# Seven block products for the FFN's first product, with parked w1 blocks, and a later request for the last eighth of w2

**Trace summary.** How to read it: one execution, slowest core, us unless ns; L and a number is a source line. 1 busy time by engine, 2 the same in 40 slices (tenths; PEclk the granted TensorE clock), 3 DMA queues, 4 the chain that set the end, 5 groups by cost and what they waited for, 6 DMA issues and landing times.

```text
span 1607.8 us, 23506 instructions; the slowest of 8 cores (1600.2 to 1607.8 us)
## 1 busy us (share of the span) xinstructions
PE 1582.3 (98%) x8484; PEld 785.1 (49%) x8484; DVE 544.1 (34%) x1495; ACT 386.4 (24%) x686; POOL 101.3 (6%) x109
## 2 busy tenths in 40 slices
PE   7999999999999999999989999999999999999998
PEld 5445445646555555555434444444444444444443
DVE  4544101201203041445553433424334334244342
ACT  2333331131221222223411403303124032131220
POOL 3322000101101010011000000000000000000000
PEclk9999999999999999999999999999999999999999
DMA  8932300835916141656964444534445344443421
GB/s 182 220 115 79 66 1 14 145 60 92 169 35 140 44 125 41 170 158 177 281 179 143 155 119 147 143 131 157 119 150 159 106 163 129 143 152 103 144 79 66
DMA packets 99329, 201.02 MB, mean 125 GB/s; under 512 B 41560, under 2 KB 41600, under 8 KB 97936
## 3 DMA queue, kind: packets, MB, share of 16 engines
q1 hardware_dynamic: 72656, 109.29, 22.8%
q10 hardware_dynamic: 18432, 67.12, 12.5%
q0 software_dynamic: 8128, 23.11, 10.2%
HBM read 172.20 MB, written 50.40 MB: 138 GB/s over the span
## 4 chain that ended last, share of the span: by engine, by line
PE 89%; DMA 7%; DVE 1%; SPq 1%; POOL 1%; issue 1%; POOLq 0%; ACT 0%; DVEq 0%; ACTq 0%
PE psC L423 16%; PE psB L465 12%; PE psA L465 12%; PE ptr L423 8%; PE psC L358 7%; PE psA L383 5%; PE psA L382 5%; PE psB L384 5%; PE psB L358 3%; PE psC L344 3%; PE ptr L358 3%; PE psB L305 2%; PE psA L305 2%; DMA xb<-x 2%; PE psC L329 2%; PE psB L344 2%
## 5 line engine op out<-in xcount | busy, mean ns | idle before, releaser
L423 PE MATMUL psC<-lt,wring 128*128 128x512 bf16 x1368 | 309.8, 379 | 1.8 <-DMA wring<-w_scr 1.8
L423 PEld LDWEIGHTS psC<-lt,wring 128*128 128x128 bf16 x1368 | 133.7, 98 | 163.1 <-issue 2.5
L865 ACT ACTIVATE hT<-psC,b1s 128x512 bf16<-128x512 f32 x171 | 117.4, 687 | 358.6 <-PE psC L423 358.6
L662 DVE TENSOR_TENSOR hT<-hT,gbc 128x512 bf16<-128x512 bf16 x256 | 106.4, 423 | 247.0 <-ACT hT L865 230.8
L382 PE MATMUL psA<-vK,pT 128*128 128x344 bf16 x528 | 163.3, 309 | 0.2 <-DVE pT L584 0.2
L383 PE MATMUL psA<-vK,pT 128*128 128x344 bf16 x528 | 163.0, 309 | 0.0
L384 PE MATMUL psB<-vK,pT 128*128 128x337 bf16 x528 | 162.0, 307 | 0.0
L423 PE MATMUL ptr<-lt,wring 128*128 128x512 bf16 x680 | 160.6, 379 | 0.0
L590 DVE RECIPROCAL small<-psB 128x1 f32<-128x1 f32 x32 | 5.4, 167 | 412.3 <-PE psB L384 412.3
L358 PE MATMUL psC<-qb,xT 128*128 128x512 bf16 (+1 forms) x576 | 126.8, 373 | 0.0
L465 PE MATMUL psA<-w2r,hT 128*128 128x512 bf16 x512 | 117.3, 383 | 0.0
(11 more groups left out here) (126 smaller groups left out, 1618.7 us busy)
## 6 DMA issues: line engine op xcount, KB each, us to landing
wring<-w_scr ACTq DMA_DIRECT2D x128, 512.0 KB, 3.7
xb<-x SPq DMA_DIRECT2D x64, 512.0 KB, 5.2
x_scr<-xb SPq DMA_DIRECT2D x32, 512.0 KB, 9.7
xo<-x_scr SPq DMA_DIRECT2D x64, 256.0 KB, 3.0
out<-xo SPq DMA_DIRECT2D x64, 256.0 KB, 2.4
w_scr<-w1s POOLq DMA_DIRECT2D x16, 512.0 KB, 12.2
ln_scr<-ln SPq DMA_DIRECT2D x32, 256.0 KB, 8.8
w2r<-w2s POOLq DMA_DIRECT2D x8, 1024.0 KB, 15.4
```

The costliest lines, as they stand in the source:

```text
L423: mm = pe.matmul(hb[hk % 3], wring[ws % SLOTS][:, kd, c:c + 128], lt[gx % 2][:, kd, :], start=(kd == 0), stop=(kd == KD - 1))
L662: v.tensor_tensor(hT[:, hc, :], hT[:, hc, :], gbc[:, hc // 4, :], ALU.mult).then_inc(e_gm, 1)
L865: s.activation(hT[:, hc, :], hb[hk % 3], AF.Gelu, bias=b1s[:, hc:hc + 1]).then_inc(e_ge, 1)
```

**Old kernel.**

| | before |
|---|---|
| median of 3 runs | 1613.41 us (1607.94 to 1614.34) |
| profiled execution | 1609.32 us |
| span of the slowest core in it | 1607.8 us (cores 1600.2 to 1607.8) |
| PE busy | 1582.3 us, 98% of the span |
| VectorE (DVE) busy | 544.1 us, 34% |
| ScalarE (ACT) busy | 386.4 us, 24% |
| DMA traffic | 201.02 MB, mean 125 GB/s |
| chain that ended last, share of PE | 89% |
| w2 eighth, issue to landing (median of 8) | 15.4 us |

**Computes.**

```python
x = x + attention(layernorm(x), Wq, Wk, Wv)      # causal, one head of width 1024
y = layernorm(x)
logits = cos(y, centroids) + y @ w_route.T       # 8 experts
gates = softmax over the two best of logits, 0 elsewhere
h = gelu(einsum('bsd,edh->bseh', y, w1) + b1)    # every expert, 512 hidden units each
expert_out = einsum('bseh,ehd->bsed', h, w2) + b2
x = x + einsum('bse,bsed->bsd', gates, expert_out)
```

**Modification.** The first product of groups 1 to 7 is formed with seven block products in place of eight. Per expert, the product has two halves of the contracted dimension, two halves of the hidden units and two halves of the tokens; each block product is eight matmuls of 128 by 128 weights on 256 columns. The sums of the w1 blocks are formed once by VectorE between the context tiles 9 to 16 (`w1_sums`) and kept in HBM; those of the layernormed tokens are formed once per group (`ln_sums`). Partial results are copied and added between the products by ScalarE (`seed`, `keep_u1`) and VectorE (`keep_u2`, `add22`, `add12`). GELU and gate then go by blocks of 256 tokens. The w1 blocks (56 per group, 256 KB each) are loaded on SyncE's queue into 23 places, some of them in memory that the group before is done with. The turned tokens of groups 1 to 7 share one buffer, loaded when the group before has finished its last block product, and the router of the next group goes behind the fourth output step. The first group keeps `hidden`. The last eighth of w2 is requested behind the last LN2 scaling, where it was requested within the last attention group (issued at 753.77 us of the span).

```diff
+RING = 8
+STREAM = [(1, 0), (6, 0), (2, 0), (1, 1), (7, 0), (5, 0), (6, 1), (4, 0), (2, 1), (3, 0), (7, 1)]
+for _k in range(2, NEXP):
+    STREAM += [(1, _k), (5, _k - 1), (4, _k - 1), (6, _k), (2, _k), (3, _k - 1), (7, _k)]
+STREAM += [(5, 7), (4, 7), (3, 7)]
+PRODUCTS = len(STREAM)
+F_BANK = (0, 2, 0, 2, 0, 2, 1, 2)
+SLOT = ([0, 1, 2, 3, 4, 5, 6, 7] + [8, 9, 10, 11] + [12, 13, 14, 15, 16, 17]
+        + [0, 1, 2, 3, 4, 5, 6, 7] + [18, 19, 20, 21, 22] + [0, 1, 2, 3, 4, 5, 6, 7]
+        + [16, 17] + [0, 1, 2, 3, 4, 5, 6, 7] + [0, 1, 2, 3, 4, 5, 6])
+UNIT_SLOTS = 23
+LOADED_LATE = (26, 19, 27, 20, 28, 21, 29, 22, 30, 23, 24, 25)
...
+            def product(gx, s, k):
+                i, kk = STREAM.index((s, k)), NEXP * (gx - 1) + k
+                pe.wait_ge(d_u[SLOT[i]], unit_landed(gx, i))
+                if s == 1:
+                    dst, mov = xb_[k % 2], lt[1][:, 0:4, 0:256]
+                    if k == 0:
+                        pe.wait_ge(d_lt[1], lt_landed(gx))
+                    if kk == 0:
+                        pe.wait_ge(e_ge, 32)
+                    if k == 1:
+                        pe.wait_ge(e_gTc, gx + 1)
+                    if kk >= 2:
+                        pe.wait_ge(e_q11, kk - 1)
+                elif s == 2:
+                    dst, mov = xb_[k % 2], lt[1][:, 4:8, 0:256]
+                    pe.wait_ge(e_dup, kk + 1)
+                elif s == 6:
+                    dst, mov = yb[k % 2], lts[:, 1]
+                    pe.wait_ge(e_dup, kk + 1)
+                    if k == 0:
+                        pe.wait_ge(e_lts, gx)
+                elif s == 7:
+                    dst, mov = yb[k % 2], lt[1][:, 0:4, 256:512]
+                    pe.wait_ge(e_su, kk + 1)
+                elif s == 4:
+                    dst, mov = yb[k % 2], lts[:, 2]
+                    pe.wait_ge(e_sw, kk + 1)
+                elif s == 5:
+                    dst, mov = po[(2 * gx + F_BANK[k]) % 4], lts[:, 0]
+                    if k < 2:
+                        pe.wait_ge(e_oe, READS * (2 * gx - 1) + 2 + 6 * k)
+                    else:
+                        pe.wait_ge(e_q12, kk - 1)
+                else:
+                    dst, mov = po[(2 * gx + F_BANK[k]) % 4], lt[1][:, 4:8, 256:512]
+                    pe.wait_ge(e_d22, kk + 1)
+                for j in range(2):
+                    for kd in range(4):
+                        mm = pe.matmul(dst[:, 256 * j:256 * j + 256],
+                                       wu[SLOT[i]][:, kd, 128 * j:128 * j + 128],
+                                       mov[:, kd, :],
+                                       start=(s in (1, 5) and j == 0 and kd == 0),
+                                       stop=(kd == 3), skip_group_check=True)
+                mm.then_inc(e_u, 1)
...
+            def last_products(gx):
+                done = NEXP * (gx - 1)
+                product(gx, 5, 7)
+                pe.wait_ge(e_q12, done + 5)
+                out_part(gx, 0, 0, 0, 8)
+                product(gx, 4, 7)
+                out_part(gx, 0, 0, 8, 14)
+                product(gx, 3, 7)
+                pe.wait_ge(e_q12, done + 7)
+                out_part(gx, 0, 1, 0, 14, opens=True)
+                out_part(gx, 0, 0, 14, 16)
+                pe.wait_ge(e_q12, done + 8)
+                pe.wait_ge(e_q22, done + 8)
+                out_bias(gx, 0, (0, 1)).then_inc(e_o, 1)
+                out_part(gx, 0, 1, 14, 16).then_inc(e_o, 1)
...
+            def hidden_products(gx):
+                product(gx, 6, 0)
+                product(gx, 2, 0)
+                product(gx, 1, 1)
+                product(gx, 7, 0)
+                product(gx, 5, 0)
+                product(gx, 6, 1)
+                product(gx, 4, 0)
+                product(gx, 2, 1)
+                product(gx, 3, 0)
+                product(gx, 7, 1)
+                for k in range(2, NEXP):
+                    product(gx, 1, k)
+                    product(gx, 5, k - 1)
+                    product(gx, 4, k - 1)
+                    product(gx, 6, k)
+                    product(gx, 2, k)
+                    product(gx, 3, k - 1)
+                    product(gx, 7, k)
...
+                if gx == 0:
+                    out_step(0, 0, 0)
+                    out_step(0, 0, 1)
+                else:
+                    hidden_products(gx)
+                    last_products(gx)
+                out_step(gx, 0, 2)
+                out_step(gx, 0, 3)
                 if gx + 1 < NG:
                     route(gx + 1)
-                for pr in range(2):
-                    for st in range(STEPS):
-                        out_step(gx, pr, st)
-                    if pr == 0 and gx + 1 < NG:
-                        turn_gates(gx + 1)
+                for st in range(4, STEPS):
+                    out_step(gx, 0, st)
+                if gx + 1 < NG:
+                    turn_gates(gx + 1)
+                for st in range(STEPS):
+                    if st == STEPS - 1 and gx + 1 < NG:
+                        product(gx + 1, 1, 0)
+                    out_step(gx, 1, st)
...
+            def keep_u2(gx, k):
+                kk = NEXP * (gx - 1) + k
+                v.wait_ge(e_u, place(gx, 7, k) + 1)
+                v.tensor_copy(swb[:], yb[k % 2]).then_inc(e_sw, 1)
+
+            def add22(gx, k):
+                kk = NEXP * (gx - 1) + k
+                v.wait_ge(e_sw, kk + 1)
+                v.wait_ge(e_u, place(gx, 5, k) + 1)
+                if kk >= 1:
+                    v.wait_ge(e_q22, kk)
+                v.tensor_tensor(po[(2 * gx + 3) % 4], po[(2 * gx + F_BANK[k]) % 4], swb[:],
+                                ALU.add).then_inc(e_d22, 1)
+
+            def add12(gx, k):
+                kk = NEXP * (gx - 1) + k
+                f = po[(2 * gx + F_BANK[k]) % 4]
+                v.wait_ge(e_su, kk + 1)
+                v.wait_ge(e_u, place(gx, 3, k) + 1)
+                v.tensor_tensor(f, f, sub[k % 2][:], ALU.add).then_inc(e_d12, 1)
...
+            def ln_sums(gx):
+                b11, b12 = lt[1][:, 0:4, 0:256], lt[1][:, 0:4, 256:512]
+                b21, b22 = lt[1][:, 4:8, 0:256], lt[1][:, 4:8, 256:512]
+                v.wait_ge(d_lt[1], lt_landed(gx))
+                v.wait_ge(e_rt, gx + 1)
+                if gx == 1:
+                    v.wait_ge(e_h, 32)
+                else:
+                    v.wait_ge(e_u, PRODUCTS * (gx - 1))
+                chain(v.tensor_tensor(lts[:, 0], b12, b11, ALU.subtract))
+                chain(v.tensor_tensor(lts[:, 1], b22, lts[:, 0], ALU.subtract))
+                v.tensor_tensor(lts[:, 2], b21, lts[:, 1], ALU.subtract)
+                v.tensor_tensor(b12, b22, b12, ALU.subtract).then_inc(e_lts, 1)
...
+            def w1_sums(e):
+                a11, a12 = w1r[:, 0, 0:4, :], w1r[:, 0, 4:8, :]
+                a21, a22 = w1r[:, 1, 0:4, :], w1r[:, 1, 4:8, :]
+                v.wait_ge(d_raw, 16 * (e + 1))
+                if e >= 1:
+                    v.wait_ge(d_ws, 16 * e)
+                chain(v.tensor_tensor(w1d[:, 0], a21, a22, ALU.add))
+                chain(v.tensor_tensor(w1d[:, 1], w1d[:, 0], a11, ALU.subtract))
+                v.tensor_tensor(w1d[:, 2], a11, a21, ALU.subtract)
+                v.tensor_tensor(w1d[:, 3], a12, w1d[:, 1], ALU.subtract).then_inc(e_ws, 1)
...
+                    gate11(gx, 0)
+                    keep_u2(gx, 0)
+                    add22(gx, 0)
+                    gate21(gx, 0)
+                    add12(gx, 0)
+                    for k in range(2, NEXP + 1):
+                        keep_u2(gx, k - 1)
+                        gate22(gx, k - 2)
+                        gate11(gx, k - 1)
+                        gate12(gx, k - 2)
+                        add22(gx, k - 1)
+                        token_sums(gx, 7 - (k - 2))
+                        gate21(gx, k - 1)
+                        add12(gx, k - 1)
+                    gate22(gx, 7)
+                    gate12(gx, 7)
+                    token_sums(gx, 0)
...
+            def seed(gx, k):
+                s.wait_ge(e_u, place(gx, 1, k) + 1)
+                s.copy(yb[k % 2], xb_[k % 2]).then_inc(e_dup, 1)
+
+            def keep_u1(gx, k):
+                kk = NEXP * (gx - 1) + k
+                s.wait_ge(e_u, place(gx, 6, k) + 1)
+                if k < 2:
+                    s.wait_ge(d_os[3 - k], 32 * gx)
+                if kk >= 2:
+                    s.wait_ge(e_d12, kk - 1)
+                s.copy(sub[k % 2][:], yb[k % 2]).then_inc(e_su, 1)
...
+            def gelu_block(k, half, th, src, done):
+                for j in range(2):
+                    hc = 4 * (7 - k) + 2 * half + j
+                    ge = s.activation(hT[:, hc, 256 * th:256 * th + 256],
+                                      src[:, 256 * j:256 * j + 256], AF.Gelu,
+                                      bias=b1s[:, hc:hc + 1])
+                ge.then_inc(done, 1)
...
+            for gx in range(1, NG):
```

(208 more changed lines are left out.)

123 lines of the change are left out of this document (88 added, 35 removed).

**After the run.** Run time went up by 1.4%.

The changed kernel takes 1633.25 us (median of 4 runs, 1631.16 to 1640.21) against 1613.88 us for the kernel before on the same chip: a ratio of 1.0138, 95% interval 1.0112 to 1.0165. It is slower by 1.4%; 1587 us had been predicted. The profiled execution took 1640.21 us, and the span of its slowest core is 1638.7 us.

A forecast was written before the change was run, and what follows sets the result against it. TensorE was taken to bound the kernel in the seven later FFN groups, where it never idles. From 1613.4 us, less 48.3 of products, plus 7 of waits and 15 for the w2 load: 1587 us, range 1571 to 1608.

The forecast's parts named there:

- the term for waits: In the seven later FFN groups: 1 us of waits allowed per group, 7 us in all, as the added work fits with little slack.
- ScalarE and VectorE beside TensorE: Per expert in the later FFN groups: ScalarE needs 4.7 us and VectorE 5.0 us, beside TensorE's 6.05 us.
- the rival mechanism: Later FFN groups: half GELU costs 0.69 us, ScalarE 6.9 us per expert, 48 us in all, about 1628 us; slower 0.10.
- The saving on TensorE: First product of the seven later FFN groups: 448 matmuls, 48.3 us instead of 55.25, 6.9 us less per group, 48.3 in all.
- The w2 term: Moved w2 load, once: requested near 807, last sums near 826, third output step near 840, not 824.55; about 15 us lost.

**Why the prediction was wrong.**

The forecast was 1587 us: 48 us of shorter products, less 7 us of waits in the seven FFN groups and 15 us for the late request of w2's last eighth. The kernel became slower, 1633.25 us against 1613.88.

**The step that failed is the term for waits, "1 us of waits per group, 7 us in all".** On the slowest core the waits in the FFN groups took 47 us, and the products at half clock behind them 15.5 us more. The term was worked out from the engines alone: ScalarE and VectorE beside TensorE. That part held. A 256-column GELU took 0.474 us (0.42 forecast) and a 512-column copy 0.586, so ScalarE needs 8 x 0.474 + 2 x 0.586 = 5.0 us per expert, and VectorE was busy for 5.3, both under TensorE's 7 x 0.874 = 6.1 us; the rival mechanism, a half GELU at the price of a whole one, did not occur. What was left out is the transfers. A group's w1 went from 16 x 512 KB to 56 x 256 KB, from 8 to 14 MB, and all of it passed to SyncE's queue, which also stores the outputs. On the slowest core TensorE waited 35.1 us for a copy that could not start until an output store had landed, since its scratch is that store's buffer, and the store stood behind 3.5 MB of gates and w1 blocks. Waits for w1 blocks took 7.7 us and short waits for output reads 4.2 us. After six of the seven stops for the copy the granted clock was at half for the next products, which cost 2.2 to 2.8 us each time, 15.5 us together.

**The main cause of the measured outcome is this traffic, felt at the shared buffer.** With the w1 blocks of six groups halved in bytes, and the shared buffer kept, the kernel took 1591.07 us, 42 us less and near the forecast, and the copy's waits fell from as much as 37 us on a core to 3.7 at most. With the buffer no longer shared by the first two experts and the bytes kept, the copy's waits were gone, but 12 to 28 us of waits for w1 blocks took their place, and the kernel took 1609.45 us. Merely issuing two of the output stores ahead of six of the ten w1 blocks gave 1611.98 us and left 22 us of waits on the slowest core, most of them for the second expert's copy. Whether the total traffic is too much, or only what one queue carries, no run separates.

**The saving on TensorE was right in kind and nearly in size.** It was forecast as 6.9 us per group; a product took 0.874 us, 56 of them 48.9 us in place of 55.25, so 6.3 us per group and 44 us in all. With the buffer apart and w2 requested early, the kernel took 1592.41 us, and three cores ended at 1569 to 1571 us, where the cores of before took 1600 to 1608: there the saving is seen.

**The w2 term was mis-sized.** It was forecast as 15 us. The last LN2 scaling ended earlier than thought (816.80 us before, on the slowest core): GpSimd's timeline shows

```profile
796.88 2.37 POOL L1238 TENSOR_SCALAR ln<-xb,small 128x1024 bf16<-128x1024 f32 x2 [1.41 <-DMA ln_scr<-ln]
799.20 0.79 POOL L1246 DMA_DIRECT2D w2r<-w2s  x1
```

so the request went out at 799.20, not near 807, and the third output step started at 829.26, not near 840 (824.55 before). With the early request put back alone the last scaling ended at 803 to 810 us on the eight cores, where it ended at 799 to 801 with the late one: moving the request itself let the scaling end sooner, which the forecast left out. That kernel took 1625.08 us, 8 us less by the medians and 11 us by the ratios to the kernel before, and TensorE entered group 1 11.6 us earlier in the mean of the cores: the term is some 11 us.

The sum with measured sizes, slowest core against slowest core: -44 us of products, +8 of the transition (TensorE reaches group 1 at 874.9 us, less the one product that it has done by then, and not at 866.5), +35 + 8 + 4 of waits, +15 at half clock, about +26 us. The waits are counted from the modelled end of the last matmul, 0.17 us after the next product could have started (a product is 1.04 us long, and the next one starts after 0.874); over the 26 waits that is 4.4 us more. The spans differ by 1638.7 - 1607.8 = 30.9 us, so the sum closes within 1 us.

A second omission is the metric. It is the slowest of eight cores, and transfers that come late do so on some cores only: by the fastest core of the changed kernel (1589 us) the forecast would have held.

**What to carry to other kernels.**

A change that buys fewer matmul columns with more weight traffic has to be costed on the transfer queue of that very stage too: the bytes per stage, what stands ahead of each transfer that somebody waits for, and how the slowest core fares, not the mean. Scratch that shares memory with a buffer on its way out ties the compute chain to the order of a transfer queue; look for such a buffer whenever "idle" ends with a store. When a wait is removed and the time falls by less than the wait, look for the next wait on the same resource before calling the first one the cause.

**What was unexpected of the hardware.**

Neighbouring cores parted. In each of the four runs of the changed kernel, one core of every pair (0 and 1, 2 and 3, 4 and 5, 6 and 7) ended 18 to 37 us ahead of the other, and in three of the four pairs which of the two it was changed from run to run (core 3 led core 2 each time). In 37 runs of the kernel before, neighbours differed by at most 13 us, once by 20; with the w1 bytes halved by at most 9. The Trainium skill, "Trainium Architecture — The Big Picture", section "The hierarchy (trn2)", says that two neighbouring NeuronCores (0 and 1, 2 and 3, ...) share one HBM stack. The spans agree with a contest inside such pairs; that it is the HBM where they meet, no run here shows.

The issue of a transfer is not of fixed price: SyncE took 0.38 us for a 256 KB block at 968.55 and 2.79 us for one at 973.35, the eighth in the row. With half the bytes, the first and the eighth took 0.50 and 0.57 us. The Trainium skill, "Perfetto Trace Analysis", section "DMA Optimizations", says that it may make sense, above all with loops or control flow, to give inputs to one issuing engine and outputs to another. ScalarE's queue, which carried w1 before, is free in these groups; moving the blocks back there, which would show whether that helps here, was not tried.
